# Beginning of a gated cross-attention block redone: FP32 products from raw weights, turns on TensorE, maxima folded on VectorE

## What was changed

Keys, values and the first chunk's queries become single FP32 products of the raw weights, so context, wk and wv are no longer split, and wq is split only for the later chunks. The first chunk's rows are turned by TensorE against an identity and moved by ScalarE. All maxima over partitions are made on VectorE by `fold`: 32x32 block turns, reductions and copies, three times for all weights. `partition_all_reduce` is gone. The loads are reordered: wq comes after context, wk and wv; Wo and W1 are loaded from ScalarE's queue, which also issues the first stacked keys; W2 goes through one buffer. The later key and value jobs are cut into steps over beats -10 to 17, the W1 splits are at beats 20 to 38, and the W2 parts at beats 41 to 54.

```diff
-LATE_KV = {6: 1, 7: 2, 8: 3, 9: 4, 10: 5, 11: 6, 12: 8}
-WO_AT = {"mag": 2, "scale": 3, "hi": 3, "lo": 4}
-W1_LOAD = {0: -9, 1: -9, 2: -9, 3: 5}
-W1_MAG = {0: 9, 1: 11, 2: 13, 3: 15}
-W1_SCALE = {0: 10, 1: 12, 2: 14, 3: 16}
-W1_HI = {0: 10, 1: 12, 2: 14, 3: 16}
-W1_LO = {0: 11, 1: 13, 2: 15, 3: 17}
-W2_LOAD = {0: 12, 1: 14, 2: 16, 3: 18}
-W2_PART = {0: 15, 1: 18, 2: 20, 3: 22}
+KV_STEPS = {4: [-10, -9, -8, -7], 5: [-6, -5, -4, -3], 6: [-2, -2, -1, -1], 7: [0, 0, 1, 1],
+            8: [2, 2, 3, 3], 9: [4, 4, 5, 5], 10: [6, 7, 8, 9], 11: [10, 11, 12, 13], 12: [14, 15, 16, 17]}
+WO_MAG = {0: -1}
+W1_MAG = {0: 0, 1: 1, 3: 8, 2: 9}
+W_FOLD = {0: 10}
+WO_HI, WO_LO = {0: 11}, {0: 12}
+W1_HI = {1: 20, 2: 27, 0: 32, 3: 37}
+W1_LO = {1: 21, 2: 28, 0: 33, 3: 38}
+W2_LOAD = {0: 13, 1: 43, 2: 47, 3: 51}
+W2_PART = {0: 41, 1: 46, 2: 50, 3: 54}
...
-        stage = {"wq": late_a[:], "wk": late_b[:], "wv": resid_stage[0], "wo": resid_stage[1]}
-        w1_stage = [resid_stage[0], late_a[:], late_b[:], resid_stage[1]]
-        w2_stage = [resid_stage[0], late_a[:], late_b[:], resid_stage[1]]
...
+        wq_raw, wo_raw = late_a[:], resid_stage[1]
+        w1_stage = [late_b[:], resid_stage[0], late_a[:], w2_raw]
+        w2_stage = resid_stage[1]
...
-        ring_jobs = [("q", 0, m) for m in range(KT)] + [("kv", 0, n) for n in range(EARLY)]
+        turn_bank = [s_ps[0][:], s_ps[1][:], m_ps[:, 0, :], m_ps[:, 1, :]]
+        first_bank = {("kv", 0, 0): y_ps, ("kv", 0, 1): d_ps, ("q", 0, 0): s_ps[0], ("q", 0, 1): s_ps[1]}
+        ring_jobs = [("kv", 0, 2), ("kv", 0, 3), ("q", 0, 2), ("q", 0, 3)]
         for beat in range(FIRST, (NCH - 1) * PERIOD + LAST):
-            once(lambda n: ring_jobs.append(("kv", 0, n)), LATE_KV, beat)
+            kv_steps(lambda n, k: ring_jobs.append(("kv", 0, n)) if k == 0 else None, beat)
...
-                for g in range(GH):
-                    for r in range(STACK):
-                        sp.dma_start(kcat[DH * r:DH * r + DH, 8 * pair + g:8 * pair + 8:GH, 0:NK],
-                                     kst[DH * g:DH * g + DH, r % 2, 2 * pair:2 * pair + 2, b * NK:(b + 1) * NK]
-                                     ).then_inc(kcat_in[pair], DMA)
+                for dst, src in key_blocks(b, pair):
+                    sp.dma_start(dst, src).then_inc(kcat_in[pair], DMA)
...
             for t in range(TILES):
                 x_load(0, t)
+            sp.dma_start(ctx_raw, ctx_t.rearrange("p k b n -> p (k b n)")).then_inc(w_in["ctx"], DMA)
+            sp.dma_start(wk_raw, wk_t).then_inc(w_in["wk"], DMA)
+            sp.dma_start(wv_raw, wv_t).then_inc(w_in["wv"], DMA)
             for dst, src in ((bias_in[:, 0:4], bq), (bias_in[:, 4:8], bk)):
                 sp.dma_start(dst, src).then_inc(w_in["bias"], DMA)
-            sp.dma_start(stage["wq"], wq_t).then_inc(w_in["wq"], DMA)
-            sp.dma_start(ctx32, ctx_t.rearrange("p k b n -> p (k b n)")).then_inc(w_in["ctx"], DMA)
-            sp.dma_start(stage["wk"], wk_t).then_inc(w_in["wk"], DMA)
-            sp.dma_start(stage["wv"], wv_t).then_inc(w_in["wv"], DMA)
             sp.dma_start(bv32, bv.partition_broadcast(P)).then_inc(w_in["bv"], DMA)
-            for t in range(TILES):
-                turn_x(0, t)
+            sp.dma_start(wq_raw, wq_t).then_inc(w_in["wq"], DMA)
...
-            sp.dma_start(stage["wo"], wo_t).then_inc(w_in["wo"], DMA)
...
+            def turn(t):
+                if t == 0:
+                    pe.wait_ge(ident_done, 1)
+                pe.wait_ge(ln1_done, t + 1)
+                for k in range(KT):
+                    last = pe.transpose(turn_bank[t][:, k * P:k * P + P], xin[:, t, k * P:k * P + P], ident[:])
+                last.then_inc(turned, 1)
+            def keys_values(n, k):
+                kind, m, h = KV_JOBS[n]
+                if k == 0:
+                    if n == 0:
+                        pe.wait_ge(w_in["ctx"], DMA)
+                        pe.wait_ge(w_in["wk"], DMA)
+                    if n == KT:
+                        pe.wait_ge(w_in["wv"], DMA)
+                        pe.wait_ge(left_ready, 1)
+                    ring_free("kv", 0, n)
                 dst = ring_bank("kv", 0, n)
-                kind, m, h = KV_JOBS[n]
                 if kind == "k":
-                    cols = slice(h * HALF, (h + 1) * HALF)
-                    product(dst[:, 0:HALF], lambda a, k: wk[:, a, k, m * P:m * P + P],
-                            lambda b, k: ctx[:, b, k, cols], KT).then_inc(kv_done, 1)
+                    cols = k * NB * NK + h * HALF
+                    last = pe.matmul(dst[:, 0:HALF], wk_raw[:, k * C + m * P:k * C + m * P + P],
+                                     ctx_raw[:, cols:cols + HALF], start=(k == 0), stop=(k == KT - 1))
                 elif kind == "v":
-                    product(dst[:], lambda a, k: ctx[:, a, k, m * NK:m * NK + P],
-                            lambda b, k: wv[:, b, k, :], KT).then_inc(kv_done, 1)
+                    cols = k * NB * NK + m * NK
+                    last = pe.matmul(dst[:], ctx_raw[:, cols:cols + P], wv_raw[:, k * C:k * C + C],
+                                     start=(k == 0), stop=(k == KT - 1))
                 else:
-                    product(dst[0:NB * LEFT, :],
-                            lambda a, k: ctx_left[:, a, k, :],
-                            lambda b, k: wv[:, b, k, :], KT).then_inc(kv_done, 1)
+                    last = pe.matmul(dst[0:NB * LEFT, :], ctx_left[:, k * NB * LEFT:(k + 1) * NB * LEFT],
+                                     wv_raw[:, k * C:k * C + C], start=(k == 0), stop=(k == KT - 1))
+                if k == KT - 1:
+                    last.then_inc(kv_done, 1)
+            def first_query(m):
+                if m == 0:
+                    pe.wait_ge(w_in["wq"], DMA)
+                    pe.wait_ge(turn_moved, TILES)
+                ring_free("q", 0, m)
+                for k in range(KT):
+                    last = pe.matmul(ring_bank("q", 0, m)[:], wq_raw[:, k * C + m * P:k * C + m * P + P],
+                                     xT_raw[:, k, :], start=(k == 0), stop=(k == KT - 1))
+                last.then_inc(q_done, 1)
...
+            for n in range(KT):
+                turn(n)
+                for k in range(KT):
+                    keys_values(n, k)
             for m in range(KT):
-                query(0, m)
-            for n in range(EARLY):
-                keys_values(n)
+                first_query(m)
             for beat in range(FIRST, (NCH - 1) * PERIOD + LAST):
                 run(value, VALUE_AT, beat)
                 run(lift_left, LEFT_AT, beat)
...
+            def move_turned(t):
+                act.wait_ge(turned, t + 1)
+                nc.scalar.copy(xT_raw[:, :, t * P:t * P + P], turn_bank[t].rearrange("p (k t) -> p k t", k=KT)
+                               ).then_inc(turn_moved, 1)
...
+            def first_keys_stacked(pair):
+                act.wait_ge(cleared, 1)
+                act.wait_ge(kv_lo, 2 * pair + 2)
+                for dst, src in key_blocks(0, pair):
+                    act.dma_start(dst, src).then_inc(kcat_in[pair], DMA)
...
             for t in range(TILES):
-                x_hi(0, t)
-            act.wait_ge(scaled, 1)
-            hi_of(stage["wq"], flat(wq[:, 0]), sc[:, 2:3], part_hi)
-            query_hi(0, 0)
-            act.wait_ge(scaled, 2)
-            hi_of(ctx32, flat(ctx[:, 0]), sc[:, 0:1], part_hi)
-            query_hi(0, 1)
-            hi_of(stage["wk"], flat(wk[:, 0]), sc[:, 1:2], part_hi)
-            query_hi(0, 2)
-            hi_of(stage["wv"], flat(wv[:, 0]), sc[:, 1:2], part_hi)
-            query_hi(0, 3)
+                move_turned(t)
+            act.dma_start(wo_raw, wo_t).then_inc(w_in["wo"], DMA)
+            for n in (0, 1, 3):
+                w1_load(n)
             act.wait_ge(w_in["small"], 5 * DMA)
             nc.scalar.activation(sc[:, 8:10], gates[:], ACT.Tanh).then_inc(gate_done, 1)
-            for n in range(EARLY):
+            for n in range(KT):
                 keys_values(n)
+            first_keys_stacked(0)
+            for m in range(KT):
+                query_hi(0, m)
+            wq_hi_part()
+            first_keys_stacked(1)
+            w1_load(2)
             for beat in range(FIRST, (NCH - 1) * PERIOD + LAST):
...
+            def fold():
+                link(nc.vector.transpose(fold_a[:], mag[:]))
+                link(nc.vector.tensor_reduce(fold_b[:, 0:1], fold_a[:], AX.X, ALU.max))
+                for q in range(1, GH):
+                    last = nc.vector.tensor_copy(fold_b[0:DH, q:q + 1], fold_b[DH * q:DH * q + DH, 0:1])
+                link(last)
+                link(nc.vector.tensor_reduce(fold_b[0:DH, 4:5], fold_b[0:DH, 0:GH], AX.X, ALU.max))
+                for q in range(GH):
+                    last = nc.vector.tensor_copy(fold_a[DH * q:DH * q + DH, :], fold_b[0:DH, 4:5].to_broadcast([DH, 32]))
+                link(last)
```

(153 more changed lines are left out.)

190 lines of the change are left out of this document (66 added, 124 removed).

## The computation

```
x = x + tanh(g_xattn) * attn(layernorm(x), ctx)            # x: 4 x 2048 x 512, ctx: 4 x 154 x 512
    q = xn @ Wq.T + bq;  k, v = split(ctx @ Wkv.T + bkv)   # 16 heads of 32
    att = softmax(q k.T / sqrt(32));  y = att v;  y @ Wo.T + bo
x = x + tanh(g_ffn) * ffn(layernorm(x))
    h = relu(xn @ w1.T + b1)                               # 2048 hidden features
    out = round_e5m10(round_e4m3(h) @ round_e4m3(w2).T + round_e5m10(b2))
```

## Baseline

| | before |
|---|---|
| median of 3 runs | 1806.55 us (1800.39 to 1806.94) |
| profiled execution | 1802.72 us, span 1800.6 us |
| PE busy | 1582.7 us (88%) |
| DVE busy | 938.5 us (52%) |
| POOL busy | 874.6 us (49%) |
| ACT busy | 811.3 us (45%) |

### One profiled run, no edit

How to read it: one execution, slowest core, us unless ns; L and a number is a source line. 1 busy time by engine, 2 the same in 40 slices (tenths; PEclk the granted TensorE clock), 3 DMA queues, 4 the chain that set the end, 5 groups by cost and what they waited for, 6 DMA issues and landing times.

```text
span 1800.6 us, 24740 instructions
## 1 busy us (share of the span) xinstructions
PE 1582.7 (88%) x9372; PEld 711.3 (40%) x9372; DVE 938.5 (52%) x1181; ACT 811.3 (45%) x1180; POOL 874.6 (49%) x927
## 2 busy tenths in 40 slices
PE   2462458999997999999989999999989999999998
PEld 0220123444443444444433444444434444444443
DVE  5555463655555464646546564646445565636231
ACT  1233434545452545545443545455444535454511
POOL 2442463646445464646445564646445555645320
PEclk9776678999999999999999999999999999999999
DMA  6141232322324131323323231313232332312010
GB/s 209 56 112 57 78 77 53 72 75 68 81 67 90 41 90 48 80 74 77 86 59 77 57 97 39 91 48 80 83 66 71 77 77 58 79 37 66 29 48 24
DMA packets 220645, 128.36 MB, mean 71 GB/s; under 512 B 169328, under 2 KB 193904, under 8 KB 218864
## 3 DMA queue, kind: packets, MB, share of 16 engines
q1 hardware_dynamic: 220528, 126.78, 27.2%
HBM read 48.20 MB, written 16.78 MB: 36 GB/s over the span
## 4 chain that ended last, share of the span: by engine, by line
PE 70%; DVE 11%; issue 7%; SPq 6%; POOL 3%; DMA 2%; ACT 1%; DVEq 0%; POOLq 0%; ACTq 0%
PE ring L418 46%; PE ring L560 13%; DVE y L820 3%; PE m_ps L478 3%; PE s_ps L503 2%; DVE resid L860 2%; DVE bns L843 2%; PE y_ps L530 2%; PE y_ps L527 2%; SPq L332 2%; PE d_ps L516 1%; DVE smax L800 1%; SPq L302 1%; SPq L343 1%; PE d_ps L519 1%
## 5 line engine op out<-in xcount | busy, mean ns | idle before, releaser
L418 PE MATMUL ring<-late_a,w 128*128 128x512 f16 x3072 | 699.4, 380 | 9.2 <-DMA late_a<-x 9.2
L418 PEld LDWEIGHTS ring<-late_a,w 128*128 128x128 f16 x3072 | 297.9, 98 | 361.5 <-issue 25.9
L947 POOL TENSOR_TENSOR pmain<-p,pmain 128x512 f16<-128x512 f32 x256 | 302.9, 1185 | 169.1 <-ACT p L613 145.0
L634 ACT ACTIVATE late_b<-ring,b_sb,wsc 128x512 fp8e4<-128x512 f32 x256 | 199.3, 779 | 356.5 <-PE ring L418 356.5
L800 DVE TENSOR_REDUCE smax<-m_ps 128x4 f32<-128x616 f32 x256 | 202.8, 792 | 216.3 <-PE m_ps L478 216.0
L820 DVE RECIPROCAL y<-d_ps 128x512 f32<-128x512 f32 x64 | 214.6, 3353 | 105.2 <-PE d_ps L519 105.2
L613 ACT ACTIVATE p<-s_ps,prob_log,sc 128x512 f32<-128x512 f32 x320 | 247.4, 773 | 3.6 <-POOL pmain L947 3.6
L560 PE MATMUL ring<-w,late_b 128*128 128x512 fp8e4 x1024 | 234.9, 387 | 1.5 <-ACT late_b L634 0.9
L418 PE MATMUL ring<-xT,wq 128*128 128x512 f16 x768 | 186.4, 395 | 40.0 <-DVE wq L716 35.2
L947 POOL TENSOR_TENSOR pleft<-p,pleft 128x512 f16<-128x512 f32 x64 | 75.4, 1178 | 293.3 <-ACT p L613 286.1
L610 ACT ACTIVATE pmain<-s_ps,prob_log,sc 128x512 f16<-128x512 f32 x256 | 198.0, 773 | 6.4 <-PE s_ps L503 6.4
(11 more groups left out here) (113 smaller groups left out, 1482.9 us busy)
## 6 DMA issues: line engine op xcount, KB each, us to landing
qstack<-qparts SPq DMA_DIRECT2D x384, 64.0 KB, 2.0
xin<-in_x SPq DMA_DIRECT2D x64, 256.0 KB, 3.1
resid<-in_x SPq DMA_DIRECT2D x64, 256.0 KB, 2.9
out_x<-resid SPq DMA_DIRECT2D x64, 256.0 KB, 2.3
resid<-in_w_t SPq DMA_DIRECT2D x4, 1024.0 KB, 4.9
xT<-x SPq DMA_TRANSPOSE x128, 2.5
late_a<-in_w_t SPq DMA_DIRECT2D x2, 1024.0 KB, 6.0
late_b<-in_w_t SPq DMA_DIRECT2D x2, 1024.0 KB, 7.0
```

The lines of the kernel that those rows point to most:

```text
L418: last = pe.matmul(dst, lhs(a, k), rhs(b, k), start=(k == 0 and p == 0), stop=(k == n_k - 1 and p == 2))
L634: nc.scalar.activation(hT[:, j, :], ring_bank("h", c, j)[:], ACT.Relu, bias=b1_sb[:, j:j + 1], scale=wsc[:, j // 4, 1:2], saturate=False). ...
L947: nc.gpsimd.tensor_tensor(part[:, 1, :], p32[:, n % 2, :], part[:, 0, :], ALU.subtract).then_inc(prob_lo, 1)
```

## On the chip

Change in run time: -4.3%.

The changed kernel takes 1725.78 us (median; 1723.74 to 1727.09) where the kernel before takes 1804.57 us: a ratio of 0.9566, 95% interval 0.9546 to 0.9586. That is 78.8 us less, against 48 forecast, and under the range of 1733 to 1785 us. The profiled execution has a span of 1725.3 us, 75.3 under that of before.

What follows compares the result with a forecast made beforehand. Before 275 us the chain of preparations and GpSimd splits was taken as the limit. First lift 8 us earlier, then 47 us of pauses and 5 us of waits off, 12 us back: 1806.5 - 48 = 1758 us, range 1733 to 1785.

Steps and rivals of the forecast that it cites:

- the gain lies ahead of the first hidden product: Whole kernel: the change acts on the first 275 us only; after that the hidden products keep TensorE busy with unchanged work.
- Pauses of GpSimd: First lift to hidden products: 24.3 us idle at five maxima plus 22.5 us at pmain splits go, 46.8 us.
- Weight waits: Between the first lift and the hidden products: some 5 us more go in waits for weights.
- The first lift: Start of the first softmax unit: it comes about 8 us earlier, at 88 instead of 96.95 us.
- FP32 products at one to two times the three f16 passes: Among the first softmax units: FP32 products cost one to two times the passes replaced, up to some 15 us more.
- the 12 us that the forecast counted back: First lift to hidden products: about 12 us come back as FP32 work and W1 splits in beats 20 to 38.
- The SyncE queue: Before the first lift: stacked keys leave this queue, which ran until 85.0 us ahead of the shift row landed at 96.9 us.
- The feared side: Full TensorE stretch: FP32 products and late W1, W2 parts stall it beyond the pauses' gain, 1820 us; slower 0.03.

## Review

### Why the prediction was wrong

The forecast was 1758 us, between 1733 and 1785; measured were 1725.78 us. The direction was right, and the gain lies ahead of the first hidden product (of the first feed-forward layer, whose products then keep TensorE busy), as was said. Sizes failed both before the first lift (the first product of a softmax unit) and between it and the hidden products.

**No single part carries the result. The main cause is that the steps between a raw weight and its use no longer stand one behind another ahead of the first chunk.** All of the 79.9 us by which the first hidden product came earlier (275.34 to 195.45 us) lies there. Of what was taken back out of the changed kernel, two parts cost most. With its three maxima put back on GpSimd it took 23.3 us longer; with the time of the context, wk and wv splits put back ahead of the first key product it took 22.1 us longer. Added to the kernel before, the folds alone (all maxima over partitions made on VectorE) took 28.7 us off, one fold for all of W1 another 12.9 us, and later W1 loads alone 5.4 us. With the stacked keys issued by SyncE again the changed kernel took 8.7 us longer. These six numbers come from two different starting points and overlap, so they are not to be added up; none is near 78.8 us.

**Pauses of GpSimd, taken as 46.8 us off the path after the first lift: found, but oversized.** They were real. In the kernel before a maximum of 0.4 us had 5.7 to 6.7 us of silence ahead of it, wherever ordinary work came before, and 6.7 to 7.8 us behind, wherever ordinary work followed. The 46.8 us even left out one pause of 7.15 us, which ended on a split of another group. With the folds alone the time from the first lift to the hidden products fell by 21.0 us (178.4 to 157.4), not by 46.8. An idle time on the path is not a gain of the same size: below it lay the serial rounds of VectorE and ScalarE, magnitude, scale, high part, low part, 9.6 to 13.6 us for a W1 quarter, which became the limit at once.

**Weight waits, taken as 5 us: undersized, as far as one run tells.** No row stood behind the 5 us. The nearest run takes the four W1 magnitudes first and folds them once, in the kernel before with the folds. It gave 12.9 us, of which up to 6.3 us can be the three folds saved; the high parts then began within 19.2 us instead of 34.5.

**The first lift, forecast 8 us earlier, came 28.4 us earlier (96.95 to 68.60 us): the step that failed most.** The 8 us were not added up from parts: the prediction wrote FP32 products down as a cost, and their gain as a few splits. It did not follow what the first key product waited for. Before, this product started at 56.31 us, behind two maxima, the split of wq, the splits of context and wk, and the query products that stood ahead of it; with raw weights it started at 12.92 us, when context and wk had landed. The split needs a scale, the scale a maximum over all of the weight, and the raw product needs neither before its eviction. With the splits' time put back ahead of it, the first lift came 24.8 us later. That is a bound and not a share, as that run also holds back products that ran beside the splits before. The shift row, which the first lift waits for last, was ready 19.9 us earlier in the changed kernel (its transpose starts at 64.47 us instead of 84.37); the other 8.5 us lie behind it, in SyncE's queue and the landing.

```profile
56.31 1.74 PE L418 MATMUL ring<-w 128*128 128x308 f16 x12 [1.58 <-DVE w L716]
```

The line is the first key product of the kernel before, which ended its wait on the low part of wk.

**FP32 products at one to two times the three f16 passes: right, at the low end.** In the changed kernel, at a granted clock of 1.00 (start, us, what):

```profile
20.46 2.24 PE L470 MATMUL ring<-w 128*128 128x308 f32 x8
...
25.05 7.03 PE L488 MATMUL s_ps<-xT,late_a 128*128 128x512 f32 x16
```

Two 512-column jobs of four products each ran in 7.03 us, 3.5 us a job, where a job of twelve f16 products took 2.6 us at full clock: 1.35 times. A key job of 308 columns took 2.24 us instead of 1.74, 1.29 times. Four passes against three would be 1.33, and the Trainium skill (FP8 and Floating Point Precision, TensorE Precision Notes) says that true FP32 takes four passes through the array; the measured times agree. By these times the eight key jobs and nine jobs of 512 columns are some 12 us more of TensorE (an estimate). How much of this was on the path, no run shows: of the 12 us that the forecast counted back for FP32 work and the W1 splits together, only the place of the splits was tried, and it was worth nothing.

**The SyncE queue: it mattered, but in another place.** The prediction let the stacked keys hold back the shift row. Putting them back in the changed kernel left the first lift at 68.8 us, but moved the first value products from 85.92 to 94.31 us, because the second pair then stood ahead of the values' DMAs. In the kernel before, the queue issued the row 2.1 us after it was ready. What held it back most were 3 MB of W1 in flight: with those loads behind it the row landed in 1.8 us instead of 8.16, and the kernel took 5.4 us less.

**The feared side, FP32 products and W1 and W2 parts beside full TensorE work: it hardly arose.** The last FP32 product and all W1 splits (the last ends at 192.79 us) lie ahead of the first hidden product at 195.45 us. Spread over beats 20 to 38 or packed into 19 to 26, the splits gave 1725.78 and 1727.25 us, no difference beyond the intervals. Only the W2 parts now lie beside the hidden products, from 200.54 us on. From the first hidden product on, the changed kernel is 4.6 us longer than the kernel before in one pair of profiles (1529.9 against 1525.3 us), within which variants of the changed kernel alone spread from 1526.6 to 1530.5 us. The granted clock there is 0.98 against 0.99. So at most a few us were lost; whether to the W2 parts, no run tried.

Left open: the kernel before with folds and one W1 fold needs 145.0 us from the first lift to the hidden products, the changed kernel 126.9. These 18.1 us were not taken apart. The 8.4 us of the keys' queue cannot simply be set against them: in the kernel with one W1 fold the values' DMAs are issued by 107.95 us, and the first value products start at 114.25 us, right behind another product. Four parts of the change had no run of their own: the first rows turned by TensorE instead of by DMA, the FP32 products apart from the splits they save, the later key and value jobs in steps, and the W2 parts moved behind the first hidden products.

### What to carry to other kernels

When a prologue prepares data for a precise product (scale, split, product), compare it with the slower product on the raw data: here a product 1.3 times as long that can start when its operand lands beat one that waits for a maximum over everything. Keep `partition_all_reduce` off GpSimd while GpSimd feeds the chain with splits; one such instruction of 0.4 us took nearly 14 us of it here. And when a wait on the chain is to go, look for the wait right below it, since the gain ends there.

### What the runs showed of the hardware

GpSimd pauses on the way back too. In the kernel before, between `PARTITION_ALL_REDUCE` and the next ordinary split lay 6.67 to 7.80 us without work, against 5.74 to 6.69 us ahead of the reduction. And small DMAs can be held up by large ones issued before them: four rows of 2 KB took 8.2 to 9.0 us from issue to landing behind 3 MB of weights, and 1.7 to 1.8 us with those loads behind them.
